# A third accumulating transfer per attention unit, and the softmax denominators read from one sum of eight

**Profile.** One profiled execution on the slowest core, in us unless ns is written; L12 is line 12 of the kernel. 1 busy time (PEld: TensorE's weight loads), 2 busy tenths in 40 slices (PEclk: granted clock), 3 DMA queues, 4 the chain that ended last, 5 costly groups with the idle time before them and its releaser, 6 DMA issues.

```text
span 1214.7 us, 27630 instructions
## 1 busy us (share of the span) xinstructions
PE 1174.9 (97%) x8021; PEld 534.8 (44%) x8021; DVE 950.3 (78%) x2139; ACT 756.4 (62%) x1461; POOL 945.3 (78%) x564
## 2 busy tenths in 40 slices
PE   5899999999999999999999999999999999997898
PEld 2244444444444444444444444444444444445675
DVE  7876787878888787878787887887888878768762
ACT  4166666676666667666666676666666666664453
POOL 4387989898988888898989898887888888883321
PEclk9699999999999999999999999999999999999999
DMA  5334444444444344344444344443444444330000
GB/s 131 102 77 98 99 91 101 97 96 95 105 93 107 84 107 93 85 96 97 99 91 106 87 107 91 109 96 89 91 97 97 90 88 91 77 70 18 18 26 26
DMA packets 55609, 106.84 MB, mean 88 GB/s; under 512 B 6132, under 2 KB 25044, under 8 KB 55572
## 3 DMA queue, kind: packets, MB, share of 16 engines
q0 software_dynamic: 18784, 67.70, 29.4%
q1 hardware_dynamic: 36006, 38.35, 9.8%
q10 hardware_dynamic: 782, 0.33, 0.1%
HBM read 22.21 MB, written 8.39 MB: 25 GB/s over the span
## 4 chain that ended last, share of the span: by engine, by line
PE 85%; DVE 8%; issue 3%; DVEq 1%; ACT 0%; POOL 0%; POOLq 0%
PE out_bank L1149 33%; PE col_bank L1139 18%; PE row_bank L1120 17%; PE den_bank L986 5%; DVE rowmax L1314 3%; DVE att_all L375 3%; PE down_bank L1576 2%; PE turn_bank L995 2%; PE turn_bank L240 1%; PE mid_bank L1596 1%; DVE norm_normed L570 1%; PE den_bank L1003 1%; PE turn_bank L251 1%; DVEq L375 1%; PE out_bank L1566 1%
## 5 line engine op out<-in xcount | busy, mean ns | idle before, releaser
L1314 DVE TENSOR_REDUCE rowmax<-row_bank 128x1 f32<-128x512 f32 x1024 | 662.0, 684 | 191.0 <-PE row_bank L1120 187.5
L1264 ACT ACTIVATE prob<-col_bank 128x512 f32<-128x512 f32 x1024 | 554.7, 594 | 287.8 <-PE col_bank L1139 285.9
L1149 PE MATMUL out_bank<-prob,v_op 128*64 128x512 f32 x2048 | 531.9, 593 | 0.2 <-ACT prob L1264 0.2
L1423 POOL TENSOR_TENSOR quad<-prob 128x1024 f32<-128x1024 f32 x128 | 301.9, 2359 | 107.2 <-ACT prob L1264 104.8
L1423 POOL TENSOR_TENSOR addend<-prob 128x1024 f32<-128x1024 f32 x128 | 310.9, 2429 | 34.6 <-ACT prob L1264 33.1
L1120 PE MATMUL row_bank<-k_op,q_op 72*64 72x512 bf16 x2048 | 325.8, 386 | 7.6 <-DVE rowmax L1314 5.6
L1139 PE MATMUL col_bank<-q_op,k_op 74*64 74x512 bf16 x2048 | 317.2, 383 | 0.1
L1139 PEld LDWEIGHTS col_bank<-q_op,k_op 74*64 74x64 bf16 x2048 | 114.7, 109 | 253.0 <-ACT prob L1264 197.9
L1120 PEld LDWEIGHTS row_bank<-k_op,q_op 72*64 72x64 bf16 x2048 | 120.6, 109 | 151.2 <-DVE rowmax L1314 63.3
L1149 PEld LDWEIGHTS out_bank<-prob,v_op 128*64 128x64 f32 x2048 | 151.0, 136 | 64.5 <-issue 1.9
L1428 POOL DMA_DIRECT2D quad<-addend x128 | 111.1, 868 | 0.6 <-POOL addend L1423 0.6
(11 more groups left out here) (207 smaller groups left out, 808.6 us busy)
## 6 DMA issues: line engine op xcount, KB each, us to landing
quad<-addend POOLq DMA_DIRECT2D x128, 512.0 KB, 4.6
k_op<-k_parts SPq DMA_DIRECT2D x63, 144.0 KB
q_op<-q_parts SPq DMA_DIRECT2D x189, 48.0 KB
v_op<-v_all SPq DMA_DIRECT2D x32, 256.0 KB, 6.0
q_parts<-along_parts SPq DMA_DIRECT2D x11, 192.0 KB, 2.8
k_parts<-along_parts SPq DMA_DIRECT2D x33, 64.0 KB, 2.1
out<-y_out SPq DMA_DIRECT2D x8, 256.0 KB, 2.3
q_op<-max_rows SPq DMA_DIRECT2D x64, 4.0 KB
```

Source lines behind the costliest of these rows:

```text
L1149: last = nc.tensor.matmul(out_bank[ih * VW:(ih + 1) * VW, :], v_op[slot // 2][:, t, :], outs.halves(prob[:, t, :])[:, :, ih, :], start=(t ...
L1264: nc.scalar.activation(prob[:, t, h * HALF:(h + 1) * HALF], col_bank[h][:, :], ACT.Exp).then_inc(exp_done, 1)
L1314: nc.vector.tensor_reduce(rowmax[:, parity, t, h:h + 1], row_bank[h][:, :], AX.X, ALU.max).then_inc(max_done, 1)
L1423: pool.tensor_tensor(dst, prob[:, 2 * k, :], prob[:, 2 * k + 1, :], ALU.add).then_inc(pair_done, 1)
```

**Old kernel.**

| what | before |
|---|---|
| median of 3 runs | 1217.85 us (1217.34 to 1218.06) |
| profiled execution, its own time | 1216.8 us |
| its span | 1214.7 us |
| TensorE (PE) busy | 1174.9 us, 97% of the span |
| VectorE, ScalarE, GpSimd busy | 950.3 us (78%), 756.4 us (62%), 945.3 us (78%) |
| denominator matmuls, line 986 | 512 records, 61.6 us busy |
| accumulating DMA `quad<-addend` | 128 issues, 868 ns of GpSimd each; 4.6 us from issue to landing |
| software DMA queue | 67.70 MB, 29.4% of 16 DMA engines' span |

**Task.**

```python
q = _lin(xn, Wq, bq).reshape(b, n, H, HD) / np.sqrt(HD)
k = _lin(xn, Wk, bk).reshape(b, n, H, HD)
score = jax.nn.softmax(jnp.einsum('bihd,bjhd->bhij', q, k), axis=-1)
v = _lin(xn, Wv, bv).reshape(b, n, R, HD)
out = jnp.einsum('bhij,bjrd->bihrd', score, v)
...
comp = jax.nn.softmax(jnp.concatenate([qv, out], axis=-1) @ Ws.T + bs, axis=3)
out = (comp * out).sum(axis=3).reshape(b, n, DIM)
```

**Patch.** One more accumulating DMA a unit (`whole`) adds the second quad sum, now in a buffer of its own, to the first, and `denominators` reads that one sum: two matmuls a unit, with two units on the four quarters of `den_bank`. It stands in step 2 of slots 1 and 3, behind a wait for the third transfer; ScalarE's copy of the denominators moves from step 1 to step 3 of slot 1. The last two units keep two quad sums (`last_denominators`). Waits for free buffers follow.

```diff
@@ -38,7 +38,6 @@
 LEAD = TB + TB // 2
 EPS = 1e-5
 LOADS = 1 + PARTS
-QUAD_SET = (1, 0, 2, 0)
 STORES = 1 + PARTS
 DMA = 16
 TWO_MINUS_ONES = struct.unpack("<f", struct.pack("<I", 0xBF80BF80))[0]
@@ -965,27 +964,41 @@
         def sem(name):
             return ctx.enter_context(nc.semaphore(name))
         self.nc, self.res, self.mix = nc, res, mix
-        self.quad = sb("quad", [P, 3, 2, SEQ])
+        self.quad = sb("quad", [P, SLOTS, SEQ])
+        self.later_quad = sb("later_quad", [P, 2, SEQ])
         self.onehot = sb("onehot", [P, SLOTS, 32])
         self.outT, self.denT = sb("outT", [P, HALF]), sb("denT", [P, HALF])
         self.out_bank, self.den_bank, self.turn_bank = pb("out_bank"), pb("den_bank"), pb("turn_bank")
         self.pv_done, self.den_done, self.quad_in = sem("pv_done"), sem("den_done"), [sem(f"quad_in{k}") for k in range(2)]
+        self.whole_in = sem("whole_in")
         self.outT_ready, self.out_turned, self.denT_ready = sem("outT_ready"), sem("out_turned"), sem("denT_ready")
         mix.den_bank = self.den_bank
 
     def halves(self, t):
         return t.rearrange("p (c h i) -> p c h i", c=TB // 2, h=2)
 
-    def denominators(self, pe, u, slot):
+    def denominators(self, pe, G, pair):
+
+        pe.wait_ge(self.whole_in, DMA * (SLOTS * G + 2 * pair + 2))
+        for ih in range(2):
+            for j in range(2):
+                q, slot = 32 * (2 * ih + j), 2 * pair + j
+                last = self.nc.tensor.matmul(self.den_bank[q:q + 32, :], self.onehot[:, slot, :],
+                                             self.halves(self.quad[:, slot, :])[:, :, ih, :],
+                                             start=(pair == 0), stop=(pair == 1))
+        last.then_inc(self.den_done, 1)
+
+    def last_denominators(self, pe):
 
         for k in range(2):
-            pe.wait_ge(self.quad_in[k], DMA * (u + 1))
-        for ih in range(2):
-            for k in range(2):
-                q = 32 * (2 * ih + k)
-                last = self.nc.tensor.matmul(self.den_bank[q:q + 32, :], self.onehot[:, slot, :],
-                                             self.halves(self.quad[:, QUAD_SET[slot], k, :])[:, :, ih, :],
-                                             start=(slot == 0), stop=(slot == SLOTS - 1))
+            pe.wait_ge(self.quad_in[k], DMA * U)
+        for slot in (SLOTS - 2, SLOTS - 1):
+            for ih in range(2):
+                for k, quads in enumerate((self.quad[:, slot, :], self.later_quad[:, slot % 2, :])):
+                    q = 32 * (2 * ih + k)
+                    last = self.nc.tensor.matmul(self.den_bank[q:q + 32, :], self.onehot[:, slot, :],
+                                                 self.halves(quads)[:, :, ih, :],
+                                                 start=False, stop=(slot == SLOTS - 1))
         last.then_inc(self.den_done, 1)
 
     def turn_out(self, pe, u):
@@ -1019,7 +1032,7 @@
                                   ACT.Copy).then_inc(self.mix.mix_in_ready, 1)
 
     def take_den(self, act, G):
-        act.wait_ge(self.den_done, SLOTS * G + SLOTS)
+        act.wait_ge(self.den_done, 2 * G + 2)
         self.nc.scalar.activation(self.denT[:, :], self.den_bank[:, :], ACT.Copy).then_inc(self.denT_ready, 1)
 
 
@@ -1044,7 +1057,7 @@
         max_parts = sb("max_parts", [P, 2, VW], BF16)
         max_part = lambda parity, m: max_parts[:, parity, m * TB:(m + 1) * TB]
         max_rows = [sb(f"max_rows{n}", [MAX_PARTS * TB, P], BF16) for n in range(2)]
-        quad, onehot = outs.quad, outs.onehot
+        quad, later_quad, onehot, whole_in = outs.quad, outs.later_quad, outs.onehot, outs.whole_in
 
         col_bank = [pb(f"col_bank{n}", [P, HALF]) for n in range(2)]
         row_bank = [pb(f"row_bank{n}", [P, HALF]) for n in range(2)]
@@ -1190,11 +1203,12 @@
                             outs.turn_out(pe, u - 1)
                             if s == 1 and not first:
                                 outs.turn_den(pe, G - 1)
-                        if t == 0 and (s == 3 or s == 1 and not first):
-                            if s == 3 and not first:
+                        if (s, t) == (1, 2) and not first:
+                            outs.denominators(pe, G - 1, 1)
+                        if (s, t) == (3, 2):
+                            if not first:
                                 pe.wait_ge(mix.den_ready, G)
-                            outs.denominators(pe, u - 3, (s - 3) % SLOTS)
-                            outs.denominators(pe, u - 2, s - 2 if s == 3 else SLOTS - 1)
+                            outs.denominators(pe, G, 0)
                         if along and (s, t) == (1, 3):
                             pe.wait_ge(max_rows_ready, u + 1)
                             if not first:
@@ -1272,7 +1286,7 @@
                             if s == 1 and not first:
                                 act.wait_ge(att_done, G)
                             outs.take_turned(act, u - 1, G if s > 0 else G - 1, (s - 1) % SLOTS)
-                        if t == 1 and s == 1 and not first:
+                        if t == 3 and s == 1 and not first:
                             outs.take_den(act, G - 1)
                         if t == 5 and s == 2 and not first:
                             mix.exps(act, G - 1)
@@ -1411,21 +1425,31 @@
 
         @block.gpsimd
         def _(pool):
-            def pairs(u, slot, k, known_free):
-
+            def pairs(G, slot, k, known_free):
+
+                u = SLOTS * G + slot
                 pool.wait_ge(exp_done, 2 * TB * u + 4 * k + 4)
                 if not known_free:
-                    if k % 2 == 0:
-                        pool.wait_ge(den_done, u - slot + (1 - SLOTS, 0, -1, 2)[slot])
+                    if k == 0:
+                        pool.wait_ge(den_done, 2 * G - 1 + slot // 2)
+                    elif k == 2:
+                        pool.wait_ge(whole_in, DMA * (u - 1))
                     else:
                         pool.wait_ge(quad_in[k // 2], DMA * u)
-                dst = quad[:, QUAD_SET[slot], k // 2, :] if k % 2 == 0 else addend[:, k // 2, :]
+                dst = (quad[:, slot, :], addend[:, 0, :], later_quad[:, slot % 2, :], addend[:, 1, :])[k]
                 pool.tensor_tensor(dst, prob[:, 2 * k, :], prob[:, 2 * k + 1, :], ALU.add).then_inc(pair_done, 1)
 
             def quads(u, slot, k):
 
                 pool.wait_ge(pair_done, TB // 2 * u + 2 * k + 2).then_inc(mix.stood, 1)
-                pool.dma_start(quad[:, QUAD_SET[slot], k, :], addend[:, k, :], accum_op=ALU.add).then_inc(quad_in[k], DMA)
+                dst = (quad[:, slot, :], later_quad[:, slot % 2, :])[k]
+                pool.dma_start(dst, addend[:, k, :], accum_op=ALU.add).then_inc(quad_in[k], DMA)
+
+            def whole(u, slot):
+
+                pool.wait_ge(quad_in[0], DMA * (u + 1)).then_inc(mix.stood, 1)
+                pool.wait_ge(quad_in[1], DMA * (u + 1)).then_inc(mix.stood, 1)
+                pool.dma_start(quad[:, slot, :], later_quad[:, slot % 2, :], accum_op=ALU.add).then_inc(whole_in, DMA)
 
             def group(G, first, last, along):
                 for s in range(SLOTS):
@@ -1437,11 +1461,13 @@
                             mix.mix(pool, G - 1)
                         if last and (s, k) == (3, 2):
                             joined.norm.root(pool, 0)
-                        pairs(u, s, k, first and (s == 0 or (s < 3 and k % 2 == 0)))
+                        pairs(G, s, k, first and (s == 0 or k == 0 or (s, k) == (1, 2)))
                         if k == 0 and not (first and s == 0):
                             quads(u - 1, (s - 1) % SLOTS, 1)
                         if k == 2:
                             quads(u, s, 0)
+                        if k == 2 and not (first and s == 0) and not (last and s == SLOTS - 1):
+                            whole(u - 1, (s - 1) % SLOTS)
                         if along and s == 0 and k == 1:
                             project.rstd_of(pool, G, 0)
                         if along and s == 0 and k == 2:
@@ -1628,8 +1654,7 @@
                 if live(k - 1):
                     reduce(k - 1)
                 if isinstance(k, int) and k == 1:
-                    for slot in (SLOTS - 2, SLOTS - 1):
-                        outs.denominators(pe, U - SLOTS + slot, slot)
+                    outs.last_denominators(pe)
 
             steps(pe, step)
```

**Forecast.** The prediction took TensorE, busy 97% of the span, as the bound. From 1217.85 us it took 29.8 us for shorter denominator events and added 5 us for waits and VectorE's denser steps: 1193 us, range 1185 to 1209.

**After the run.** The edit hardly moved the run time (+0.44%).

| what | before | after |
|---|---|---|
| median of 6 runs | 1217.91 us (1217.34 to 1218.57) | 1223.02 us (1221.53 to 1225.42) |
| ratio | 1 | 1.0044, 95% interval 1.0031 to 1.0057 |
| profiled execution, its own time / span | 1216.8 / 1214.7 us | 1222.59 / 1220.5 us |

The kernel is 0.44% slower. The page after: engines (busy us, share, instructions), the software queue (packets, MB, share), the chain of waits, one group of instructions, and the DMA issues (KB, us to landing).

A forecast was written before the change was run, and what follows sets the result against it.

The forecast's parts named there:

- What bounds the loop: TensorE, busy 97% of the span, bounds the kernel where the change acts; ScalarE, VectorE and GpSimd have idle time there.
- The gain: Denominator matmuls in the loop: 31 events go from 1.92 to about 0.96 us each, 29.8 us less.
- Is the third sum there in time: Third transfer lands near 628.4 us, TensorE reaches step 2's denominators at about 629.0: half a microsecond left, some events wait.
- the price of the third transfer: Denominator events' waits and VectorE's denser steps: 0.15 us an event, about 5 us; GpSimd's extra issues should not bind.
- The forecast's other side: Third transfer lands 2 us later, each event waits about 1.5 us: 17 us lost, 1235 us; slower by over 0.2%: 0.08.

**Why the prediction missed.**

**What bounds the loop: right for the events, wrong for GpSimd.** TensorE was named as the bound. Where nothing else came in the way, its gain was kept: in groups 12 to 14, which start behind groups that have no projection along with them, slot 1 went from 16.99 us to between 16.34 and 16.46, slot 3 from 16.6 to between 15.8 and 15.9, and slot 0 stayed at 15.2. But all other engines were said to have idle time there. In a slot 3 with a projection GpSimd idled only 0.5 us before the change, and not at all after; most of its 7 us of idle time in a group lay in other slots.

**The gain: right.** Forecast were 31 events at 0.96 us, 29.8 us, less some 5 us for waits and denser steps, so 24.8. One event took 1.06 us instead of 1.92, and without the half-clock stretches slots 1 and 3 became 25.6 us shorter in sum over the 30 units that can be measured so (13.8 in slot 3; 3.8 in slot 1, to which five stretches of 1.59 us are added back).

**Is the third sum there in time: right.** The forecast left half a microsecond between its landing and TensorE; the trace has 0.43 us in the place that was reckoned, and all waits of the denominator matmuls for it come to 1.0 us.

**The step that failed: the price of the third transfer, "I take 0.15 us an event off for that and for VectorE's denser steps, about 5 us in all".** This covers only the matmuls that read its sum, and for these it was enough. The forecast let the operand loads slow the third transfer; what the transfer does to them was put at nothing, and GpSimd's extra issues were held to be free because they are fewer microseconds than its idle time in a group.

The main cost lies with a reader two transfers away. Along with groups 0 to 10 a projection runs, which stores operands for later units; SyncE issues these stores, then the loads of operands, then the load of the next unit's maxima. In the eleven groups that start behind such a group, the third transfer of slot 3 is issued on GpSimd just ahead of the subtraction that the projection's stores wait for, and it runs right behind another accumulating transfer. In the typical one of these groups the stores were issued 1.93 instead of 0.44 us into slot 0, their packets began at 5.2 instead of 2.0 us, the operand loads came behind them, and the 4 KB of maxima, without which slot 1 can't start at 15.2 us, went at 16.2 us instead of 13.6. TensorE stood 20.2 us in sum for them, and slot 0 grew by 23.3 us. Five times the granted clock then fell to half for 3.4 us, 8 us more. That is 31 us against a gain of 25.6, and the loop grew by 5.7 us.

**What shows it.** With that one transfer of a group left out the kernel took 1199.69 us instead of 1223.02, and the wait for the maxima fell from 20.2 to 1.6 us. The stores were then still issued 0.76 us later than before the change, since slot 3 is 1.0 us shorter on TensorE than it was; so the shorter stage used up a part of the slack, and the transfer the rest. Its two parts were separated: with its bytes cut to a sixteenth, the issue kept, the kernel took 1209.82 us; with all bytes but its issue moved behind the subtraction, 1214.85 us. Issued one pair earlier, where GpSimd had to wait for its input, the stores became later still and the kernel took 1227.91 us. With the maxima's load ahead of the values' in SyncE's queue it took 1212.75 us. What the same waits would have cost at a full clock was not tried; the 8 us rest on the length of the units that met a stretch.

The Trainium skill, page "DMA: Bandwidth & Descriptors", section "Queues, rings and completion order", says that a DMA engine with work in several queues takes turns between them, and drains a whole packet of several descriptors from one before it turns to the next. How much of a 512 KB transfer one such packet holds no run here shows. Such turns show in one case and hardly in the other. In groups 2 to 10 of the change, where the stores were issued some 1.6 us behind the transfer that GpSimd had queued, none of their 768 packets moved before 5.0 us, and fewer than 90 before that transfer's end at 5.4 us. With the subtraction put ahead of that transfer, some 590 to 690 of the 768 moved before it ended.

The forecast's other side (each event waiting 1.5 us for a late sum, 1235 us) had the right sign but named the wrong reader.

**What to carry to other kernels.**

An added transfer has two prices beside the wait of its own reader: the place in the program of the engine that issues it, and the time for which it keeps the DMA engines from everything that is queued next. Follow each transfer that is already queued near it to its last reader, small ones too, and compare the slack there (here the maxima's packets went at 13.6 us for a start at 15.2, and less the time to land) with the transfer's own time on the engines (2.7 us) before calling idle DMA free. Count an engine's idle time in the stretch where the new issue stands: GpSimd's 7 us in a group were 0.5 us there. And when TensorE's part of a stage gets shorter, the other engines and the same transfers have less time to be done.

**What the runs showed of the hardware.**

- Two accumulating transfers of 512 KB queued one behind the other landed after 4.5 and 6.8 us; in one stretch they kept the 16 engines full for some 5.4 us.
- Consecutive records of GpSimd overlapped by up to 1.1 us, so a longer record was no slower instruction: the subtraction of 128x512 had a record of 1.50 us before the change, 2.25 after it and 2.07 without the third transfer ahead of it, but from the end of the record before it to its own end it took some 1.2 us each time.
- SyncE's own issues grew longer while its transfers could not move: three stores took 3.24 us to issue instead of 2.23, two of them while none of the stores' packets had moved yet.
- Waits of 1.7 to 2.6 us of a TensorE that was otherwise busy without a gap were followed, five times in eleven, by 3.4 us at half the granted clock. In all traces of this change and its variants, 18 of 29 such waits of 1.6 to 2.7 us for the maxima were followed by one, and none of 24 waits of 0.35 to 1.45 us.
